# Cross-attention and a four-layer feed-forward on eight cores: the last layer's operands change places, its output leaves transposed

## The chip, the cores and the metric

One Trainium2 chip, all eight cores, float32 data (products in the fp32r format of TensorE). The batch of 32 sequences is split over the cores, four to each; the cores never talk to each other. The metric is the device time of the slowest core, in microseconds.

## What is computed

```python
def reference(x, ctx_1024, ...):                 # x (32,112,256), ctx (32,375,256)
    x = x + xattn(_layernorm(x), ctx_1024, ...)   # 16 heads of 64, softmax over 375 keys, Wo, bo
    x = x + ffn(_layernorm(x), ...)
    return x

def ffn(x):                                       # all scales are one number per output column
    h = silu(tlin(x, w1_w, w1_s)) * tlin(x, w2_w, w2_s)      # 256 -> 1024
    h = gelu(tlin(h, h1_w, h1_s))                            # 1024 -> 1024
    h = gelu(tlin(h, h2_w, h2_s))                            # 1024 -> 1024
    return tlin(h, w3_w, w3_s)                               # 1024 -> 256
# tlin(x, w, s) = einsum('bsi,oi->bso', x, w) * s, the weights w are -1, 0 or 1
```

The change touches the last line of `ffn` and the residual sum behind it.

## The kernel before

Each core owns four sequences (`E = 4`) of 112 rows (`NQ`), 448 rows in all (`ROWS`). Attention runs in eight groups of four head pairs; TensorE goes through a list of units written out by hand (`USERS`, L113 to L152), and each unit has a PSUM bank by that list. After the last group come the feed-forward's units: G and H (the two gated products), M and N (the two hidden layers, `HC = 8` units each, one per block of 128 hidden columns), and F (the last layer).

In G, H, M and N the weights are stationary and the activations move: a unit of M or N is 16 matmuls, 8 chunks `k` of the contraction by 2 parts of the activation (`a_hi` and `a_lo`, or `b_hi` and `b_lo`: a rounded head and the rest), each of 448 columns (`passes`, L889 to L893). The output stands as columns of 128 hidden units by 448 rows. ScalarE applies gelu into `full`, VectorE casts it to the head (L1547) and subtracts for the tail (L1549), and raises `hidden_ready`, for which the next layer waits, chunk by chunk.

The last layer is the other way round. `down(r, k)` (L962) has the activation of one sequence `r` stationary (112 columns) and the weights `w3_tile` moving, 256 columns; 4 sequences by 8 chunks by 2 parts are 64 matmuls:

```python
for k in range(HC // 2):
    pe.wait_ge(hidden_ready, LAST + k + 1)
    for r in range(E):
        down(r, k)
pe.wait_ge(hidden_ready, LAST + HC)
for r in range(E):
    for k in range(HC // 2, HC):
        last = down(r, k)
    last.then_inc(unit_ready, 1)
```

For each `r` VectorE then multiplies by the scales (`s3_rows`, one copy per partition, a load of its own) and adds the residual `x` (L1559, L1562), and SyncE (r = 0, 2) and ScalarE (r = 1, 3) store 112 rows of 256. ScalarE waits for all the stores at the end.

At the start SyncE issues all loads from one queue in the order of the code (L555 to L572). `first` holds the first key weights and the small vectors in one row per partition; GpSimd copies the small vectors out (L625). `x` is the sixth issue on that queue, and VectorE's statistics of it (L1261) stand behind the splitting of three weight blocks.

SBUF is laid out by hand with a running address (`sb`); the early feed-forward weights `ff_early` are the last tile.

Of the kernel before, what the change touches and what calls it, by code (L numbers as in the profile page):

```python
# [51 lines left out]
SMALL_COLS = {"lnc_w": KC, "lnc_b": KC, "lnl_w": KC, "lnl_b": KC, "s1": HC, "s2": HC, "t1": HC, "t2": HC}  # L52
# [29 lines left out]
UNITS_BEFORE_LAST_ROWS = 7  # L82
COPY, COPY_LANES = 512, 3
# [48 lines left out]
def users_of_group(t):  # L132
# [7 lines left out]
    if sums_early(t):  # L140
# [10 lines left out]
            + [("M", m) for m in range(HC - 2, HC)] + [("N", m) for m in range(HC)] + [("F", r) for r in range(E)])  # L151
# [153 lines left out]
def program(nc, io, out):  # L305
    ff_copy = nc.dram_tensor("ff_copy", [P, FF_COLS], F32, kind="Internal").ap()
    with ExitStack() as ctx:
# [29 lines left out]
        wkv_lo = sb("wkv_lo", [P, KC, 2 * INNER], F32R)  # L337
        wo_hi = sb("wo_hi", [P, PAIRS, DIM], F32R)
# [38 lines left out]
        lnc_w, lnc_b, lnl_w, lnl_b, s1, s2, t1, t2 = (smalls[:, SMALL_FIRST[n]:SMALL_FIRST[n] + SMALL_COLS[n]] for n in SMALL_COLS)  # L377
# [17 lines left out]
        early_at = place["next"]  # L395
# [27 lines left out]
        y = x1_n  # L423
# [9 lines left out]
        wo_in, bo_in, s3_in = sem("wo_in"), sem("bo_in"), sem("s3_in")  # L433
# [31 lines left out]
        scaled_rows, summed, stored = sem("scaled_rows"), sem("summed"), sem("stored")  # L465
# [50 lines left out]
        with nc.Block() as block:  # L516
            @block.sync
            def _(sp):
# [40 lines left out]
                sp.dma_start(x[:], io["x"].rearrange("e n d -> n e d")).then_inc(x_loaded, 16)  # L559
# [10 lines left out]
                sp.dma_start(s3_rows[:], io["s3"]).then_inc(s3_in, 16)  # L570
# [19 lines left out]
                for r in range(0, E, 2):  # L590
                    sp.wait_ge(summed, r + 1)
                    sp.dma_start(out[r], y[:, r, :]).then_inc(stored, 16)

            @block.gpsimd
            def _(pool):
# [30 lines left out]
                for t in range(GROUPS):  # L626
# [3 lines left out]
                    if t == 1:  # L630
                        pool.wait_ge(bo_in, 16)
                        pool.wait_ge(x_normed, E)
                        for e in range(E):
                            nc.gpsimd.tensor_tensor(x[:, e, :], x[:, e, :], bo_rows[0:NQ, :], ALU.add).then_inc(x_biased, 1)
                        pool.wait_ge(x_biased, E)

            @block.tensor
            def _(pe):
# [319 lines left out]
                def last_products(exact):  # L958
                    w_of, x_of = views(exact)
                    hidden("N", h2_tile, act_b, MIDDLE, w_of, x_of)  # L960
                    ps = [open_ff(("F", r)) for r in range(E)]

                    def down(r, k):
                        for i in range(2):
                            made = nc.tensor.matmul(ps[r][0:NQ, 0:DIM], x_of(act_a[i][:, k, r * NQ:(r + 1) * NQ]),  # L965
                                                    w_of(w3_tile[:, k, :]), start=k + i == 0, stop=k == HC - 1 and i == 1)
                        return made

                    for k in range(HC // 2):
                        pe.wait_ge(hidden_ready, LAST + k + 1)  # L970
                        for r in range(E):
                            down(r, k)
                    pe.wait_ge(hidden_ready, LAST + HC)
                    for r in range(E):
                        for k in range(HC // 2, HC):
                            last = down(r, k)
                        last.then_inc(unit_ready, 1)

                    pe.wait_ge(summed, 2)
# [48 lines left out]
            def _(act):  # L1028
# [170 lines left out]
                for r in range(1, E, 2):  # L1199
                    act.wait_ge(summed, r + 1)  # L1200
                    act.dma_start(out[r], y[:, r, :]).then_inc(stored, 16)
                act.wait_ge(stored, 16 * E)

            @block.vector
            def _(dve):
# [52 lines left out]
                def latent_stats():  # L1258
                    dve.wait_ge(x_loaded, 16)
                    for e in range(E):  # L1260
                        nc.vector.bn_stats(x_stats[0:NQ, e, :], x[:, e, :]).then_inc(x_stats_done, 1)  # L1261
# [346 lines left out]
```

## Time and profile before

| | us |
|---|---|
| median of 3 runs | 229.45 (229.26 to 230.01) |
| the profiled execution | 229.19 |
| its span on the slowest core, core 3 | 227.3 (cores: 225.3 to 227.3) |
| TensorE busy | 219.4 (96% of the span) |
| VectorE busy | 170.8 (75%) |
| ScalarE busy | 109.1 (48%) |
| granted TensorE clock | 0.997 to 1.000 on the eight cores |

The span is from the first to the last instruction of a core; the profiled execution's time is 1.9 us more than its span. TensorE is at work from 20 us almost to the end, so the question for each part of the change is what of it lies on TensorE's row, what lies behind its last matmul, and what lies before 20 us.

### The profile page before, as it was taken

The numbers are of one execution on the slowest core, as the hardware profiler recorded it, in microseconds if no ns is written. First come the engines' busy times: TensorE is split into PE (matmuls) and PEld (weight loads), VectorE is DVE, ScalarE is ACT, GpSimd is POOL, SyncE is SP. The second block draws the span as 40 slices with busy tenths as digits, with TensorE's granted clock in tenths as the row PEclk, the third lists the DMA queues.
The fourth block names the chain that finished last, engine by engine and source line by source line (L and its number), as shares of the span: only waits on it lengthen the run. The fifth ranks groups of instructions, "written<-read, shape, count | busy, mean of one in ns | idle before, by whom it ended". The sixth has DMA issues, their size and how long they took to land.

```text
span 227.3 us, 5326 instructions; the slowest of 8 cores (225.3 to 227.3 us)
## 1 busy us (share of the span) xinstructions
PE 219.4 (96%) x2184; PEld 200.7 (88%) x2184; DVE 170.8 (75%) x359; ACT 109.1 (48%) x196; POOL 15.2 (7%) x50
## 2 busy tenths in 40 slices
PE   7799999999999999999999999999999999999992
PEld 7588999898799898999998998999999989999992
DVE  2898999999956999949989869955999943332334
ACT  2478688643542745479567597236852221222100
POOL 3000600000830014000000000000000000000000
PEclk9999999999999999999999999999999999999999
DMA  6999967678874876797676720499500000000003
GB/s 121 247 347 283 274 133 156 116 140 150 155 143 110 256 216 201 203 231 178 146 146 139 168 66 3 127 265 315 223 0 0 0 3 0 0 0 3 0 0 87
DMA packets 13097, 30.40 MB, mean 134 GB/s; under 512 B 1424, under 2 KB 2960, under 8 KB 12816
## 3 DMA queue, kind: packets, MB, share of 16 engines
q1 hardware_dynamic: 12672, 29.68, 51.8%
q8 instruction: 19, 0.31, 0.6%
q10 hardware_dynamic: 400, 0.36, 0.5%
q14 instruction: 6, 0.05, 0.1%
HBM read 29.58 MB, written 11.99 MB: 183 GB/s over the span
## 4 chain that ended last, share of the span: by engine, by line
PE 90%; DVE 6%; DMA 2%; issue 1%; ACT 0%; DVEq 0%; ACTq 0%
PE banks L658 36%; PE banks L891 29%; PE banks L742 9%; PE banks L773 8%; PE banks L965 3%; DMA ctx_in<-in_ctx_dram 2%; PE banks L666 1%; PE banks L760 1%; DVE wkv_lo L1422 1%; DVE x_n L1273 1%; DVE x_stats L1261 1%; PE banks L783 1%; PE banks L792 1%; PE banks L815 0%; DVE stats L1212 0%
## 5 line engine op out<-in xcount | busy, mean ns | idle before, releaser
L1197 ACT ACTIVATE full<-banks,smalls 128x448 f32<-128x448 f32 x16 | 9.9, 635 | 37.7 <-PE banks L891 28.7
L1091 ACT ACTIVATE probs<-banks 128x672 f32<-128x672 f32 x32 | 21.0, 734 | 12.4 <-PE banks L742 12.4
L1312 DVE RECIPROCAL oT<-banks 128x448 f32<-128x448 f32 (+1 forms) x8 | 22.2, 2775 | 1.7 <-PE banks L760 1.7
L891 PE MATMUL banks<-b_lo,h 128*128 128x448 f32 x64 | 23.4, 365 | 0.0
L891 PE MATMUL banks<-b_hi,h 128*128 128x448 f32 x64 | 23.4, 365 | 0.0
L891 PE MATMUL banks<-a_hi,ff_early 128*128 128x448 f32 x64 | 23.3, 364 | 0.0
L891 PE MATMUL banks<-a_lo,ff_early 128*128 128x448 f32 x64 | 23.2, 362 | 0.0
L1046 ACT COPY keys<-banks 128x375 f32<-128x375 f32 x32 | 15.0, 472 | 16.7 <-PE banks L658 16.7
L742 PE MATMUL banks<-q_full,keys 64*64 64x112 f32 x768 | 21.7, 260 | 0.7 <-issue 0.7
L742 PEld LDWEIGHTS banks<-q_full,keys 64*64 64x64 f32 x768 | 19.1, 133 | 2.9 <-issue 1.5
L1050 ACT COPY v<-banks 128x512 f32<-128x512 f32 x24 | 14.1, 587 | 14.0 <-PE banks L658 14.0
L658 PE MATMUL banks<-ctxT_hi,wkv_hi 128*128 128x376 f32 x60 | 20.4, 339 | 0.1
L658 PE MATMUL banks<-ctxT_hi,wkv_lo 128*128 128x376 f32 x60 | 20.1, 335 | 0.0
L658 PE MATMUL banks<-ctxT_lo,wkv_hi 128*128 128x376 f32 x60 | 20.1, 335 | 0.0
L658 PE MATMUL banks<-wkv_hi,ctxT_hi 128*128 128x512 f32 x48 | 19.6, 408 | 0.0
L773 PEld LDWEIGHTS banks<-probs,v 128*64 128x64 f32 x360 | 17.4, 136 | 1.9 <-issue 1.7
L773 PE MATMUL banks<-probs,v 128*64 128x112 f32 x360 | 19.1, 261 | 0.0
L658 PE MATMUL banks<-wkv_hi,ctxT_lo 128*128 128x512 f32 x48 | 18.8, 391 | 0.0
L658 PE MATMUL banks<-wkv_lo,ctxT_hi 128*128 128x512 f32 x48 | 18.8, 391 | 0.0
L1547 DVE CAST a_hi<-full 128x448 fp32r<-128x448 f32 x8 | 3.1, 393 | 17.6 <-ACT full L1197 17.6
L1280 DVE TENSOR_SCALAR probs<-probs 128x672 f32<-128x672 f32 x32 | 14.8, 505 | 1.0 <-ACT probs L1091 0.3
L891 PE MATMUL banks<-f_hi,ff_early 128*128 128x224 f32 (+1 forms) x52 | 13.5, 297 | 0.0
(177 smaller groups left out, 491.5 us busy)
## 6 DMA issues: line engine op xcount, KB each, us to landing
ff_copy<-in_ff_dram SPq DMA_DIRECT2D x44, 256.0 KB, 5.3
ff_early<-ff_copy SPq DMA_DIRECT2D x12, 512.0 KB, 5.1
h<-ff_copy SPq DMA_DIRECT2D x8, 512.0 KB, 10.7
ctx_in<-in_ctx_dram SPq DMA_DIRECT2D x3, 384.0 KB, 13.7
raw_q<-in_wq_dram SPq DMA_DIRECT2D x4, 256.0 KB, 9.5
raw_o<-in_wo_dram SPq DMA_DIRECT2D x1, 1024.0 KB, 13.4
w<-ff_copy SPq DMA_DIRECT2D x1, 1024.0 KB, 15.8
raw_kv_K<-in_wkv_K_dram SPq DMA_DIRECT2D x3, 256.0 KB, 9.1
```

The source lines that it names most:

```text
L658: last = nc.tensor.matmul(out, a, b, start=start and n == 0, stop=stop and n == len(passes) - 1)
L742: last = nc.tensor.matmul(banks[first:first + HALF, slot_bank(g, h), c * NQ:(c + 1) * NQ], keys[rows, m, c * SP_ + first:c * SP_ + first + ...
L773: last = nc.tensor.matmul(ps[h * D:(h + 1) * D, n * NQ:(n + 1) * NQ], v[0:KEYS_IN[c], c, 2 * (g % PAIRS) + h, :], probs[0:KEYS_IN[c], g % ...
L891: made = nc.tensor.matmul(ps, w_of(w[:, k, m * P:(m + 1) * P]), x_of(part[i][:, k, cols]), start=first and i == 0, stop=last and i == 1)
L965: made = nc.tensor.matmul(ps[r][0:NQ, 0:DIM], x_of(act_a[i][:, k, r * NQ:(r + 1) * NQ]), w_of(w3_tile[:, k, :]), start=k + i == 0, stop=k ...
L1046: nc.scalar.copy(keys[:, m, 0:SK], bank(("K", e, m))[:, 0:SK]).then_inc(act_emptied, 1)
L1050: nc.scalar.copy(v[:, c, 8 * half:8 * half + 8, :], bank(("V", e, half, c))[0:SP_, :].rearrange("p (h d) -> p h d", d=D)).then_inc(act_emp ...
L1091: nc.scalar.activation(probs[:, g % PROBS].rearrange("p h c n -> p h (c n)"), banks[0:SP_, first:first + 2, 0:SC * NQ], ACT.Exp).then_inc( ...
L1197: nc.scalar.activation(full[:, m % 2, :], bank((name, m))[:, 0:ROWS], ACT.Gelu, scale=s[:, m:m + 1]).then_inc(act_emptied, 1)
L1280: nc.vector.tensor_scalar(p, p, float(np.exp(-CLIP)), float(np.exp(CLIP)), ALU.max, ALU.min).then_inc(clipped, 1)
L1312: nc.vector.reciprocal(rden[:, cols], bank(("S", t))[:, cols]).then_inc(rden_ready, 1)
L1547: nc.vector.tensor_copy(dst[0][:, m, :], full[:, m % 2, :]).then_inc(hidden_heads, 1)
```

## The change

The last layer becomes two units, one for each half `h` of the 256 output columns. The weights `w3_tile[:, k, h * 128 : h * 128 + 128]` are stationary and all 448 rows of the activation move: 2 halves by 8 chunks by 2 parts are 32 matmuls. The order is half 1 for chunks 0 to 3, half 0 whole, half 1 for chunks 4 to 7. The output stands transposed in PSUM, 128 output columns by 448 rows, and goes to DRAM so; the host turns it back (a reshape and a transpose).

The residual must be transposed too. VectorE turns it in blocks of 32 by 32 (`turn_x`, 32 instructions of 32 partitions x 4 x 32), spread behind the first six chunks of layer N. Since blocks of 32 reach past row 112, `x` gets 128 partitions and the last 32 are cleared at the start, for which SyncE waits before it loads `x`. Scale and residual are one instruction per piece (half 0 whole, half 1 in two pieces of two sequences), the scales one number per partition, taken from `smalls`; the load of `s3_rows` falls away, and the row of `first` grows from 552 to 554 numbers. `xT` lies over `x1_n`, `yT` over `wo_hi`. `ff_early` starts at the next address that is 64 modulo 128 bytes; it did so before.

```diff
-SMALL_COLS = {..., "t2": HC}
+SMALL_COLS = {..., "t2": HC, "s3": KC}
...
-            + [("M", m) for m in range(HC - 2, HC)] + [("N", m) for m in range(HC)] + [("F", r) for r in range(E)])
+            + [("M", m) for m in range(HC - 2, HC)] + [("N", m) for m in range(HC)] + [("F", h) for h in range(KC)])
...
-        x = sb("x", [NQ, E, DIM])
+        x = sb("x", [P, E, DIM])
+        x1_at = place["next"]
         x1_n = sb("x1_n", [NQ, E, DIM])
-        s3_rows = sb("s3_rows", [P, DIM])
+        (xT,), end = over(x1_at, ("xT", [P, KC, E, P], F32))
...
-        early_at = place["next"]
+        early_at = place["next"] = -(-(place["next"] - HALF_LINE) // LINE) * LINE + HALF_LINE
...
-                sp.dma_start(x[:], io["x"].rearrange("e n d -> n e d")).then_inc(x_loaded, 16)
+                sp.wait_ge(x_cleared, 1)
+                sp.dma_start(x[0:NQ], io["x"].rearrange("e n d -> n e d")).then_inc(x_loaded, 16)
...
-                sp.dma_start(s3_rows[:], io["s3"]).then_inc(s3_in, 16)
...
-                for r in range(0, E, 2):
-                    sp.wait_ge(summed, r + 1)
-                    sp.dma_start(out[r], y[:, r, :]).then_inc(stored, 16)
+                sp.wait_ge(summed, 1)
+                sp.dma_start(out[0], yT[:, 0, :]).then_inc(stored, 16)
+                sp.wait_ge(summed, 3)
+                sp.dma_start(out[1, :, HALF_ROWS:ROWS], yT[:, 1, HALF_ROWS:ROWS]).then_inc(stored, 16)
...
+                    ps = [open_ff(("F", h)) for h in range(KC)]
+
+                    def down(h, k):
+                        pe.wait_ge(hidden_ready, LAST + k + 1)
+                        return passes(ps[h][:, 0:ROWS], w3_tile, act_a, k, h, slice(0, ROWS), k == 0, k == HC - 1, w_of, x_of)
 
                     for k in range(HC // 2):
...
+                        down(1, k)
+                    for k in range(HC):
+                        last = down(0, k)
+                    last.then_inc(unit_ready, 1)
+                    for k in range(HC // 2, HC):
+                        last = down(1, k)
+                    last.then_inc(unit_ready, 1)
...
-                for r in range(1, E, 2):
-                    act.wait_ge(summed, r + 1)
-                    act.dma_start(out[r], y[:, r, :]).then_inc(stored, 16)
-                act.wait_ge(stored, 16 * E)
+                act.wait_ge(summed, 2)
+                act.dma_start(out[1, :, 0:HALF_ROWS], yT[:, 1, 0:HALF_ROWS]).then_inc(stored, 16)
+                act.wait_ge(stored, 16 * 3)
...
+                nc.vector.memset(x[P - BLOCK:P], 0.0).then_inc(x_cleared, 1)
...
+                def turn_x(turns):
+
+                    for n in turns:
+                        rows, quad = divmod(n, P // BLOCK)
+                        if n == 0:
+                            dve.wait_ge(x1_ready, E)
+                            wait_ready(dve, ("T", E - 1))
+                        cols = slice(quad * BLOCK, (quad + 1) * BLOCK)
+                        rows = slice(rows * BLOCK, (rows + 1) * BLOCK)
+                        for h in range(KC):
+                            last = nc.vector.transpose(xT[cols, h, :, rows], x[rows, :, h * P + quad * BLOCK:h * P + (quad + 1) * BLOCK])
+                        last.then_inc(x_turned, 1)
...
+                        if stage == 1:
+                            turn_x(range(TURNS)[TURNS_BEHIND * m:TURNS_BEHIND * (m + 1)])
...
-                dve.wait_ge(s3_in, 16)
-                for r in range(E):
-                    wait_ready(dve, ("F", r))
-                    nc.vector.tensor_tensor(y[:, r, :], bank(("F", r))[0:NQ, 0:DIM], s3_rows[0:NQ, :], ALU.mult
-                                            ).then_inc(dve_emptied, 1)
-                    wait_emptied(dve, ("F", r), "D")
-                    nc.vector.tensor_tensor(y[:, r, :], y[:, r, :], x[:, r, :], ALU.add).then_inc(summed, 1)
+                dve.wait_ge(x_turned, TURNS)
+                for h, batch in ((0, slice(0, E)), (1, slice(0, E // 2)), (1, slice(E // 2, E))):
+                    wait_ready(dve, ("F", h))
+                    nc.vector.scalar_tensor_tensor(
+                        out=yT[:, h, :].rearrange("p (e n) -> p e n", n=NQ)[:, batch, :],
+                        in0=bank(("F", h))[:, 0:ROWS].rearrange("p (e n) -> p e n", n=NQ)[:, batch, :], scalar=s3[:, h:h + 1],
+                        in1=xT[:, h, batch, 0:NQ], op0=ALU.mult, op1=ALU.add).then_inc(summed, 1)
```

VectorE's end, before (the last two chunks of layer N, then the last layer's rows; `x_n` is the tile `x1_n`, `s_rows` is `s3_rows`):

```order
L1547 CAST a_hi<-full 128x448 [waits act_emptied]
L1549 TENSOR_TENSOR a_lo<-full,a_hi 128x448 [waits hidden_heads]
L1559 TENSOR_TENSOR x_n<-banks,s_rows 112x256 [waits unit_ready,s3_in]
L1562 TENSOR_TENSOR x_n<-x_n,x 112x256 [waits dve_emptied]
L1559 TENSOR_TENSOR x_n<-banks,s_rows 112x256 [waits unit_ready]
```

The same place now, from the fifth chunk of layer N on:

```order
L1565 CAST a_hi<-full 128x448 [waits act_emptied]
L1567 TENSOR_TENSOR a_lo<-full,a_hi 128x448 [waits hidden_heads]
L1541 STREAM_TRANSPOSE xT<-x 32x4x32 x6
L1565 CAST a_hi<-full 128x448 [waits act_emptied]
L1567 TENSOR_TENSOR a_lo<-full,a_hi 128x448 [waits hidden_heads]
L1541 STREAM_TRANSPOSE xT<-x 32x4x32 x2
L1565 CAST a_hi<-full 128x448 [waits act_emptied]
L1567 TENSOR_TENSOR a_lo<-full,a_hi 128x448 [waits hidden_heads]
L1565 CAST a_hi<-full 128x448 [waits act_emptied]
L1567 TENSOR_TENSOR a_lo<-full,a_hi 128x448 [waits hidden_heads]
L1579 SCALAR_TENSOR_TENSOR yT<-banks,smalls,xT 128x448 [waits unit_ready,x_turned]
L1579 SCALAR_TENSOR_TENSOR yT<-banks,smalls,xT 128x224 [waits unit_ready] x2
```

Behind each of the first five chunks stand six transposes, behind the sixth two, behind the last two none; eight instructions at the end became three.

SyncE's start, before and now (the loads in the order of issue):

```order
L549 DMA raw_kv_VL<-in_wkv_VL_dram 128x1024
L559 DMA x<-in_x_dram 112x4x256
L552 DMA raw_q_107<-in_wq_dram 128x512
```

```order
L556 DMA raw_kv_VL<-in_wkv_VL_dram 128x1024
L567 DMA x<-in_x_dram 112x4x256 [waits x_cleared]
L559 DMA raw_q_107<-in_wq_dram 128x512
```

The load of `x` and all behind it now wait for VectorE's clearing; nothing else moved ahead of it.

## Rows read from the trace of the kernel before

**Rows 1.** Page: busy time by engine, and the chain that ended last.
```profile
PE 219.4 (96%) x2184; PEld 200.7 (88%) x2184; DVE 170.8 (75%) x359; ACT 109.1 (48%) x196; POOL 15.2 (7%) x50
...
PE 90%; DVE 6%; DMA 2%; issue 1%; ACT 0%; DVEq 0%; ACTq 0%
```

**Rows 2.** Chain of waits, core 3: start, us, what; its last three pieces.
```profile
215.76 7.54 PE banks L965 x64
223.32 0.43 DVE x_n L1559
223.78 0.42 DVE x_n L1562
```

**Rows 3.** Timeline, TensorE: start, length, line; layer N's last unit, F's ends.
```profile
212.15 0.36 PE L891 MATMUL banks<-b_lo,h 128*128 128x448 f32 x1
...
215.39 0.37 PE L891 MATMUL banks<-b_lo,h 128*128 128x448 f32 x1
215.60 0.28 PE L965 MATMUL banks<-w,a_hi 128*112 128x256 f32 x1
...
223.00 0.28 PE L965 MATMUL banks<-w,a_lo 128*112 128x256 f32 x1
```

**Rows 4.** Windows of core 3: us, busy (count), granted clock; layer F.
```profile
215.60:223.28 7.68, 7.68 (x65) 7.46 (x63) 3.56 (x8) 0.64 (x1) 0.00 (x0) 1.00 0.06 18
```

**Rows 5.** Timeline, VectorE in layer N: first chunk, seventh, last.
```profile
196.60 0.40 DVE L1547 CAST a_hi<-full 128x448 fp32r<-128x448 f32 x1 [5.03 <-ACT full L1197]
...
213.22 0.39 DVE L1547 CAST a_hi<-full 128x448 fp32r<-128x448 f32 x1 [2.19 <-ACT full L1197]
...
216.47 0.40 DVE L1547 CAST a_hi<-full 128x448 fp32r<-128x448 f32 x1 [2.19 <-ACT full L1197]
216.90 0.62 DVE L1549 TENSOR_TENSOR a_lo<-full,a_hi 128x448 fp32r<-128x448 f32 x1
```

**Rows 6.** Groups by line from 150 us on: one-source VectorE work of 1 and 256 columns.
```profile
L1371 DVE TENSOR_SCALAR x_n<-x,x_mv,x_rstd 112x256 f32<-112x256 f32 x1 | 0.4, 415 | 0.0
...
L286 DVE TENSOR_SCALAR x_mv<-x_mv 112x1 f32<-112x1 f32 x1 | 0.2, 154 | 0.0
```

**Rows 7.** Timeline, VectorE: the gate's product, whole and in two halves.
```profile
159.79 0.68 DVE L1522 SCALAR_TENSOR_TENSOR full<-banks,smalls,gate 128x448 f32<-128x448 f32 x1
...
161.14 0.81 DVE L1522 SCALAR_TENSOR_TENSOR full<-banks,smalls,gate 128x224 f32<-128x224 f32 x2
```

**Rows 8.** DMA issues by line: KB each, us to landing; then the last issue.
```profile
out_dram<-x_n SPq DMA_DIRECT2D x2, 112.0 KB, 2.1
out_dram<-x_n ACTq DMA_DIRECT2D x2, 112.0 KB, 2.4
...
ff_copy<-in_ff_dram SPq DMA_DIRECT2D x44, 256.0 KB, 5.3
...
224.24 0.32 ACTq L1201 DMA_DIRECT2D out_dram<-x_n  x1
```

**Rows 9.** The start: issues and landing of `x`, and who stands near it.
```profile
3.07 0.43 SPq L559 DMA_DIRECT2D x<-in_x_dram  x1
...
x<-in_x_dram SPq DMA_DIRECT2D x1, 448.0 KB, 10.0
...
0.85 0.06 DVE L1433 MEMSET mv<- 128x6 f32 x1
...
4.49 1.08 DVE L1212 BATCH_NORM_STATS2 stats<-ctx_in 128x6 f32<-128x256 f32 x3 [3.54 <-DMA ctx_in<-in_ctx_dram]
...
12.56 1.23 DVE L1422 TENSOR_TENSOR wkv_lo<-raw_kv_VL,wkv_hi 128x1024 fp32r<-128x1024 f32 x1
13.70 0.42 DVE L1261 BATCH_NORM_STATS2 x_stats<-x 112x6 f32<-112x256 f32 x1
```

**Rows 10.** Timeline, the load of `first`: ScalarE's cast, VectorE's subtraction.
```profile
7.63 0.62 ACT L1101 CAST wkv_hi<-raw_first 128x512 fp32r<-128x512 f32 x1 [4.93 <-DMA raw_first<-in_first_dram]
...
8.73 0.68 DVE L1422 TENSOR_TENSOR wkv_lo<-raw_first,wkv_hi 128x512 fp32r<-128x512 f32 x1
```

More of the change, by code:

```diff
@@ L82 @@
 UNITS_BEFORE_LAST_ROWS = 7
+BLOCK = 32
+LINE, HALF_LINE = 128, 64
+TURNS, TURNS_BEHIND = (P // BLOCK) ** 2, 3
 COPY, COPY_LANES = 512, 3
@@ L337, in program @@
         wkv_lo = sb("wkv_lo", [P, KC, 2 * INNER], F32R)
+        wo_at = place["next"]
         wo_hi = sb("wo_hi", [P, PAIRS, DIM], F32R)
@@ L371, in program @@
         v_end = place["next"]
-        x = sb("x", [NQ, E, DIM])
+        x = sb("x", [P, E, DIM])
+        x1_at = place["next"]
         x1_n = sb("x1_n", [NQ, E, DIM])
-        s3_rows = sb("s3_rows", [P, DIM])
+        (xT,), end = over(x1_at, ("xT", [P, KC, E, P], F32))
+        assert end <= place["next"]
         ident = sb("ident", [P, P])
         smalls = sb("smalls", [P, SMALLS])
-        lnc_w, lnc_b, lnl_w, lnl_b, s1, s2, t1, t2 = (smalls[:, SMALL_FIRST[n]:SMALL_FIRST[n] + SMALL_COLS[n]] for n in SMALL_COLS)
+        lnc_w, lnc_b, lnl_w, lnl_b, s1, s2, t1, t2, s3 = (smalls[:, SMALL_FIRST[n]:SMALL_FIRST[n] + SMALL_COLS[n]] for n in SMALL_COLS)
         q_w, q_b = sb("q_w", [P, KC]), sb("q_b", [P, KC])
@@ L422, in program @@
         act_b = [b_hi, b_lo]
-        y = x1_n
+        (yT,), end = over(wo_at, ("yT", [P, KC, ROWS], F32))
+        assert end <= ctx_at
         def early_part(name, chunks):
@@ L960, in last_products @@
                     hidden("N", h2_tile, act_b, MIDDLE, w_of, x_of)
[L961 to L967, printed above, removed]
-                    for k in range(HC // 2):
-                        pe.wait_ge(hidden_ready, LAST + k + 1)
-                        for r in range(E):
[L972 to L979, printed above, removed]
+                    ps = [open_ff(("F", h)) for h in range(KC)]
+                    def down(h, k):
+                        pe.wait_ge(hidden_ready, LAST + k + 1)
+                        return passes(ps[h][:, 0:ROWS], w3_tile, act_a, k, h, slice(0, ROWS), k == 0, k == HC - 1, w_of, x_of)
+                    for k in range(HC // 2):
+                        down(1, k)
[5 more added lines that the diff above has]
+                    last.then_inc(unit_ready, 1)
+                    pe.wait_ge(summed, 1)
                 pe.wait_ge(ident_set, 2)
@@ L1584 @@
         "ff": np.concatenate([chunked(a[ff + n + "_w"].T).reshape(P, -1) for n in W_COLS], 1),
-        "s3": np.broadcast_to(a[ff + "w3_s"], (P, DIM)),
     }
@@ L1603 @@
           for n, w in feeds[0].items()}
-    out = nc.dram_tensor("out_dram", [E, NQ, DIM], F32, kind="ExternalOutput").ap()
+    out = nc.dram_tensor("out_dram", [KC, P, ROWS], F32, kind="ExternalOutput").ap()
     program(nc, io, out)
     result = run_bass_kernel_spmd(nc, feeds, core_ids=list(range(CORES)))
-    return np.concatenate([result.results[c]["out_dram"] for c in range(CORES)], 0)
+    return np.concatenate([result.results[c]["out_dram"].reshape(DIM, E, NQ).transpose(1, 2, 0) for c in range(CORES)], 0)
```

21 lines of the change are left out of this document (10 added, 11 removed).

## The prediction

> **What bounds the kernel now.** I read the page's busy shares and the chain that ended last first. TensorE is busy for 219.4 of 227.3 us and makes up 90% of the chain [rows 1], so a part of the change counts in one of three places: on TensorE's row, behind its last matmul, or in the loads before it runs without a break. Next I read the end of the chain: 64 matmuls of the last layer, F, then one multiplication and one addition on VectorE [rows 2]. So both TensorE's work in F and what VectorE does behind the last matmul are on the path. The window of F shows TensorE busy for all of its 7.68 us at a granted clock of 1.00, its upper level of 2.4 GHz [rows 4]: the matmuls set the pace there, no wait does. I then timed matmuls by the distance of their starts in the timeline, since the 280 to 370 ns of a single one overlap with its neighbours. The last question was what VectorE has idle in layer N: it waits 2.19 us before each chunk [rows 5].
>
> **TensorE in F.** Removed: 64 matmuls, from the start of the first at 215.60 to the end of the last at 223.00 + 0.28 = 223.28; the 63 distances are 7.40 us, 0.1175 each [rows 3]. Added: 32 matmuls with 128 stationary and 448 moving columns. That form is in layer N already, with the same operands on either side (weights stand, activations move): 16 distances between 212.15 and 215.39 are 3.24 us, 0.2025 each [rows 3]. So F will take 31 x 0.2025 + 0.37 = 6.65 us in place of 7.68: **-1.03**. The products are the same; what is saved is what each matmul costs beside its columns: 64 x 256 = 16,384 columns become 32 x 448 = 14,336, and half as many matmuls pay for their start. Bounds: a distance of 0.1975 to 0.2075 would move the sum by 0.15 either way.
>
> By these rows a matmul of 448 columns costs 15.8 ns more than its 448 / 2.4 = 186.7 ns, and one of 256 columns 10.8 ns more than 106.7. The Trainium skill (TensorE: Matmul & The Clock Gate, "Back-to-back issue gap") gives columns / 2.4 plus 2.5 ns, 189.2 and 109.2 ns here. By that rule the matmuls saved would be 64 x 109.2 - 32 x 189.2 = 0.93 us, an estimate from the page. The trace doesn't agree with its figures, and I stay with the trace.
>
> **Waits in F.** The old code waits for chunks 0 to 3 one by one and then for all eight, at its 33rd matmul. The new code needs chunks 0 to 3 in its first 8 matmuls, 4 to 7 in the next 16; chunk 7 is needed at the 23rd, 22 x 0.2025 = 4.46 us after the start, at 220.06. It is ready at 216.90 + 0.62 = 217.52 [rows 5]: 2.5 us to spare. Nothing is added here as long as VectorE is not late.
>
> **VectorE's transposes.** 32 instructions of 32 partitions by 128 elements. The trace has none. The nearest rows are one-source instructions: 154 ns for one column, 415 ns for 256 [rows 6]; 128 columns lie half-way, and I take 0.285 us. Six of them behind a chunk are 1.7 us of 2.19 idle, so they cost **0**. The bounds: at 0.154 us it is 0.9 us, at 0.415 us 2.5 us per chunk, which makes VectorE 0.3 us later with each of five chunks; but behind the sixth stand only two, behind the last two none, where 2.19 us of idle time a chunk take back 1.5 us. Either end costs 0. ScalarE needs `full` back only two chunks later, and TensorE's banks are emptied by ScalarE, so nobody else waits on VectorE there. The Trainium skill (VectorE: DVE Perf Modes, "The three transpose paths") has 311 ns for 128 by 128 in bf16; six of those would be an estimated 1.9 us, also under the idle time. No run so far shows that figure.
>
> **Behind the last matmul.** Before: VectorE starts 0.04 after 223.28 and ends at 223.78 + 0.42 = 224.20, so 0.92 us for the last piece [rows 2]. Now: half 0 is ready 8 matmuls earlier, 1.6 us, and its one instruction takes 0.68 [rows 7]; it is over in time. Half 1 is two instructions of 224 columns, PSUM and a scalar per partition as in the gate's product, where two halves take 0.81 together [rows 7]. With the same 0.04 that is 0.85: **-0.07**. Bounds: -0.10 to +0.05, since the second operand is read here in pieces of 112.
>
> **The stores.** Before, the last store goes out at 224.24 on ScalarE's queue; a store of 112 KB lands in 2.1 to 2.4 us [rows 8]. Now the last one has 112 KB too (128 pieces of 896 bytes in place of 112 of 1,024) and goes out on SyncE's queue, behind the 224 KB of half 0. That one leaves at 215.60 + 23 x 0.2025 + 0.37 + 0.04 + 0.68 = 221.35, the last at 222.25 + 0.85 = 223.10. I take **0** for the stores. Lower bound: -0.3 (SyncE's queue is 0.3 us quicker in these rows). Upper: 256 KB took 5.3 us in the load phase [rows 8]; half 0 landing at 226.6, as late as the old kernel's last store (224.24 + 2.4 = 226.6), would give back all 1.1.
>
> **The start.** Clearing 32 partitions by 1,024 columns stands in VectorE's first gap: it begins at about 0.85 and VectorE next works at 4.49 [rows 9]. The nearest 1,024 columns are 1.23 us, the other end is a small clearing of 0.06; so it is over by 2.1 at the latest, SyncE issues `x` at 3.07 and nothing waits. If that cover were gone, all of SyncE's later loads would wait with it. `x` lands at 3.07 + 10.0 = 13.07 and is read at 13.70 [rows 9]: 0.6 us to spare. The row of `first` grows by 8 bytes; ScalarE's cast starts when it lands, at 7.63, ends at 8.25, and VectorE comes to it at 8.73 [rows 10]: 0.48 us to spare. The dropped load of the scales (128 KB, an issue behind the one of `bo`) frees about 0.5 us of SyncE's queue in a place where nobody waits: 0. `ff_early` keeps its address modulo 128, so its matmuls in G, H and M have no reason to move.
>
> **Sum.** -1.03 - 0.07 = -1.10 us against the profiled execution: 229.19 - 1.10 = 228.09. The median of the runs is 0.26 above the profiled one, so I expect a median of 229.45 - 1.10 = 228.35, rounded **228.3**.
>
> **Rivals.**
> - *The stores give it back.* Half 0's 224 KB land late, or the store behind it on the same queue does. For it: 256 KB in 5.3 us. Against: that was among other loads; here the queues are empty. The last matmul is 1 us earlier all the same, but the end comes at about the old place: 229.2, no change that can be told. Chance 0.12.
> - *VectorE becomes the bound: slower.* Transposes of t us each. If they fill all idle time, the last `a_lo` comes at 196.60 + 8 x 1.05 + 32 t = 205.0 + 32 t; TensorE then has 10 matmuls left, and F ends at 207.2 + 32 t. The wait begins to show at t = 0.47 (205.0 + 32 t = 220.06), and the whole is slower by 0.7 us from 207.2 + 32 t = 224.0, t = 0.53. At t = 0.6 F ends at 226.4, 3.1 after the old end: 229.45 + 3.1 - 0.07 = 232.5. Against: 0.6 us is more than 256 columns take in rows 6. For it: an instruction that no row shows. Chance 0.06.
> - *The start slips.* A row of 2,216 bytes lands more than 0.48 us later, or the clearing holds SyncE for over a microsecond. Then the delay is passed through VectorE's chain to TensorE; a load 30% slower (1.8 us) would cost 1.3 and give 229.7. Chance 0.04.
> - *It does not do what it says.* The order now shows 32 matmuls of 128x448 against 64 of 112x256, so this is left only as a pace other than layer N's, which is in the range.
>
> **How the numbers follow.** A measurement of this kernel can tell about 0.3%, 0.7 us, from no change, so 228.76 is the line for faster. The forecast has a chance of 0.75, with its own range 227.8 to 228.7. The rest: stores 0.12 (within 0.3%), a slipping start 0.04 and VectorE 0.06 (mostly slower), 0.03 for what I don't see. With a part of the forecast lost across the line by scatter of the runs (they spread by 0.75 us): faster 0.74, same 0.18, slower 0.08. The range reaches from 227.6, the best of all bounds (-0.15, -0.03, -0.3 and some scatter) to 229.3, which takes in the stores' case.
>
> **What would show it.** Right: 32 matmuls in F at 0.2025 apart, from first start to last end 6.65 us; no wait of TensorE in F; transposes under 0.37 us each; 0.85 us from the last matmul to the last sum; last landing about 2.1 to 2.4 us later; VectorE's first statistics of `x` still at 13.7 and TensorE's unbroken work still from 20.0. Wrong: a wait for `a_lo` in F, a landing of half 0 behind that of the last piece, other units of TensorE at a different pace, or a start that comes later.

## The result, and the profile after

| | before | changed |
|---|---|---|
| median (20 runs each, side by side) | 229.12 us | 228.63 us |
| ratio | | 0.9978, 95% interval 0.9967 to 0.9988 |
| the profiled execution | 229.19 | 228.44 |
| its spans, slowest core; mean of eight | 227.3; 226.33 | 226.6; 226.06 |

The change gives 0.5 us where 1.1 were forecast. The median lies in the range (227.6 to 229.3), but the gain of 0.22% is under the 0.3% that the prediction called faster: the case with a chance of 0.74 did not come about, and the outcome is the one that "the stores give it back" describes, by part of its mechanism. The ratio leaves out one run before and two of the changed kernel, of 254.9 to 257.1 us; the granted clock fell to 0.82 on some cores of those two.

The end of layer F on the slowest core, core 5 (timeline: start, length, line, operation), with TensorE's first and last matmul, VectorE's two sums and the three stores:

```profile
215.09 0.37 PE L899 MATMUL banks<-a_hi,w 128*128 128x448 f32 x1
...
220.23 0.68 DVE L1579 SCALAR_TENSOR_TENSOR yT<-banks,smalls,xT 128x448 f32<-128x448 f32 x1 [3.21 <-PE banks L899]
...
220.94 0.34 SPq L598 DMA_DIRECT2D out_dram<-yT  x1
...
221.38 0.36 PE L899 MATMUL banks<-a_lo,w 128*128 128x448 f32 x1
221.78 0.81 DVE L1579 SCALAR_TENSOR_TENSOR yT<-banks,smalls,xT 128x224 f32<-128x224 f32 x2 [0.87 <-PE banks L899]
222.26 0.35 ACTq L1205 DMA_DIRECT2D out_dram<-yT  x1
222.62 0.34 SPq L600 DMA_DIRECT2D out_dram<-yT  x1
```

F runs from 215.09 to 221.38 + 0.36 = 221.74: 6.65 us, and the window shows TensorE busy in all of it (the same view as [rows 4]):

```profile
215.09:221.74 6.65, 6.65 (x33) 5.82 (x31) 1.70 (x3) 0.64 (x1) 0.00 (x0) 1.00 0.00 2
```

VectorE follows 0.04 us behind and is done 0.85 us after the last matmul (221.78 + 0.81 = 222.59). The stores are another matter. This is the DMA view of the same core from 221 us to the end (40 slices: busy tenths, GB/s; then queues; then each issue's KB and microseconds to landing):

```profile
DMA  0010049986200006979820000000000000400000
GB/s 0 0 59 0 0 179 450 371 320 256 77 0 0 0 13 237 333 263 346 301 71 13 13 13 26 26 26 19 26 19 0 0 0 0 117 0 0 0 0 0
...
q8 instruction: 2, 0.03, 2.9%
q14 instruction: 1, 0.01, 0.5%
issues: line engine op xcount, KB each, median us to landing
out_dram<-yT SPq DMA_DIRECT2D x1, 224.0 KB, 2.8
out_dram<-yT ACTq DMA_DIRECT2D x1, 112.0 KB, 1.9
out_dram<-yT SPq DMA_DIRECT2D x1, 112.0 KB, 3.3
```

The last 112 KB need 3.3 us, where 112 KB took 2.1 and 2.4 before [rows 8] (the old kernel's last store by itself 2.3 us on core 3, 1.9 to 3.0 on the eight cores). The 2.8 and 1.9 us of the two other stores are too short. Each store sends one report for each of the 16 DMA engines, all to one counter, and the view gives a store the next 16 that arrive, whichever store they are of. The records of packets in the next section give 4.1 us for half 0's store and 3.4 for ScalarE's. Most of the bytes don't move slowly: behind the busy slices of the last two stores the rate falls from 240 to 350 GB/s to between 13 and 26, about a sixteenth, and stays there for over a microsecond. One DMA engine is left with work, the other fifteen have none.

There is a second loss, in layer M, which the change does not touch. Ten distances from its last unit, before (core 3):

```profile
187.05 0.36 PE L891 MATMUL banks<-a_lo,ff_early 128*128 128x448 f32 x1
...
189.05 0.36 PE L891 MATMUL banks<-a_lo,ff_early 128*128 128x448 f32 x1
```

and after (core 5):

```profile
186.93 0.37 PE L899 MATMUL banks<-a_lo,ff_early 128*128 128x448 f32 x1
...
188.95 0.36 PE L899 MATMUL banks<-a_lo,ff_early 128*128 128x448 f32 x1
```

2.00 us against 2.02. That looks like nothing, but the first 96 matmuls of M have it on every core: (last start - first start) / 95 is 0.2000 on all eight cores before and 0.2022 to 0.2023 on all eight after.

Where the time went, as the mean of the eight cores of either profile (each stage from its first matmul to the next stage's):

| stage | before | changed | difference |
|---|---|---|---|
| start to the first product of H and G | 148.43 | 148.13 | -0.30 |
| G and H | 14.30 | 14.32 | +0.02 |
| M | 25.93 | 26.20 | **+0.27** |
| N | 25.95 | 25.94 | -0.01 |
| F, to the end of the last matmul | 7.68 | 6.65 | **-1.03** |
| from there to the last store's issue | 0.95 | 0.88 | -0.08 |
| from there to the end of the span | 3.09 | 3.95 | **+0.86** |
| sum | 226.33 | 226.06 | -0.27 |

The first line may be scatter between single executions; its cause was not looked for. The old layer in another run, on another chip (b1 below), comes to the same place at 148.22. Without it the rest adds up to +0.03, nothing: what the last layer gave, its stores and layer M took back. A mean of cores is not the slowest core, and by the medians of 20 runs 0.5 us are left.

### The profile page after: what moved, and what is told of

Same layout as the page of the kernel before. It is cut to its first block, busy times and chain, and to the rows that moved or that the text cites. A ratio compares the mean times of both kernels' runs of the same rounds, so it can differ in the third digit from the quotient of the medians.

```text
span 226.6 us, 5288 instructions; the slowest of 8 cores (225.7 to 226.6 us)
## 1 busy us (share of the span) xinstructions
PE 219.6 (97%) x2152; PEld 200.0 (88%) x2152; DVE 177.7 (78%) x387; ACT 109.2 (48%) x196; POOL 15.2 (7%) x50
## 4 chain that ended last, share of the span: by engine, by line
PE 94%; DVE 2%; DMA 1%; issue 0%; DVEq 0%
PE banks L666 39%; PE banks L899 32%; PE banks L750 9%; PE banks L781 8%; DMA ctx_in<-in_ctx_dram 1%; PE banks L674 1%; PE banks L768 1%; PE banks L800 1%; PE banks L791 1%; PE banks L823 0%; DVE stats L1216 0%; PE banks L710 0%; PE banks L716 0%; PE banks L684 0%; PE banks L711 0%
## 5 line engine op out<-in xcount | busy, mean ns | idle before, releaser
L899 PE MATMUL banks<-f_lo,ff_early 128*128 128x224 f32 (+1 forms) x52 | 13.4, 296 | 0.0
```

What stands on the lines that cost most here:

```text
L899: made = nc.tensor.matmul(ps, w_of(w[:, k, m * P:(m + 1) * P]), x_of(part[i][:, k, cols]), start=first and i == 0, stop=last and i == 1)
```

## What holds the last store

In the trace's records of single DMA packets the engine that is left last had something else to do. The records name a packet's queue and not its engine; that these packets are on one engine follows from their order, one at a time, and from the one report that is missing. Core 5, in order of time:

```
221.96 - 223.64  queue q8 (instructions): one packet of 16,384 bytes, 1.68 us, on one of the 16 engines
222.67 - 223.01  15 of 16 reports of half 0's store
223.62 - 224.58  all 8 packets (1,792 bytes) that half 0's store has on the 16th engine; report 225.07
224.58 - 225.19  that engine alone: packets of 896 bytes of both last stores in turns, 75 ns a pair
225.69, 225.88  the last reports of ScalarE's store and of the last one
```

The fetch starts 1.05 us behind the sum for which TensorE waits at its end, `summed` 1 at 220.91. This wait is a part of the change that the prediction had not read, and it is not among the lines shown ahead of it:

```diff
-                    pe.wait_ge(summed, 2)
+                    pe.wait_ge(summed, 1)
```

The old code waits for `summed` 2, and there the same fetch starts at 223.36, 1.05 us behind 222.31. On the engine that has the fetch, everything that comes behind it queues up. A second fetch of the same size follows 3.1 to 4.4 us later.

The fetch was there before the change as well, at about the same distance from the last matmul's end (on the mean of eight cores it starts 0.36 us behind it before, 0.28 now). What is new is what waits behind it. From the end of the fetch to the end of the span it takes 2.38 to 2.50 us on the eight cores before and 2.96 to 3.05 on the eight cores now, however early or late the fetch is: 0.54 us more on average. The fetch itself is over 0.24 us later behind the last matmul (1.81 us and 1.57). Together that is the 0.78 by which the end lies further behind the last matmul. In the changed kernel half 0's store of 224 KB, issued 1.0 us ahead of the fetch on core 5, has its whole share of that engine behind it, 0.96 us, and the two pieces come behind that. That the 0.54 us are this share was not tested by itself; e2 and e11, which send half 0 out earlier, speak for it.

Theory: the store that meets the fetch is late, wherever the wait puts it. Rivals: the last store is late since it is the second on its own queue; since its packets are smaller or more; or since three stores overlap. The first four runs ask mainly about the rivals.

**e1, one last store:** half 1 as one sum and one store of 224 KB.

```diff
-                for h, batch in ((0, slice(0, E)), (1, slice(0, E // 2)), (1, slice(E // 2, E))):
+                for h, batch in ((0, slice(0, E)), (1, slice(0, E))):
...
-                act.dma_start(out[1, :, 0:HALF_ROWS], yT[:, 1, 0:HALF_ROWS]).then_inc(stored, 16)
+                act.dma_start(out[1], yT[:, 1, :]).then_inc(stored, 16)
```

> Half 1 gets one sum of 448 columns and one store of 224 KB on ScalarE's queue, in place of two of each. In the changed kernel the last store (112 KB, SyncE's queue, behind half 0's 224 KB of the same queue) lands 3.0 to 3.4 us after its issue on all eight cores, where the old kernel's last one took 2.2 to 2.7. Theory Q: it is late because half 0's store is still in flight in front of it on its own queue. Then the last store, alone on its queue, takes the 2.8 us that half 0's takes, and from the last matmul's end to the landing it is 0.04 + 0.68 + 0.03 + 2.8 = 3.55 us in place of 0.04 + 0.81 + 0.03 + 3.2 = 4.1: 0.5 us faster than the changed kernel. Rival S: it is late because two other stores share the DMA engines, whatever queue they are on. Then 224 KB beside the end of half 0's take 3.3 us or more and the time stays where it is.

227.66 us, 0.9958 of the kernel before (0.9942 to 0.9974). By the reports of the late engine half 0 lands in 3.5 to 4.3 us (3.9 to 4.3 in the changed kernel), the last 224 KB in 2.5 to 2.7 on five cores and 3.3 on three; from the last matmul to the end it is 4.05 to 4.26 and 4.77 to 4.83 us (4.62 to 5.09 in the changed kernel). Twice the bytes land as soon or sooner, so it is not their number. From the end of the fetch to the end of the span it is 2.57 to 2.73 us, against 2.96 to 3.05 with two last stores. The packets are twice as large here; that small ones are not the reason is shown by e2 and e6, where pieces of 896-byte packets land in 1.7 to 2.0.

**e2, half 0 first:** half 0's 16 matmuls ahead of half 1's, so that its store goes out at about 218.7.

```diff
-                    for k in range(HC // 2):
-                        down(1, k)
-                    for k in range(HC):
-                        last = down(0, k)
-                    last.then_inc(unit_ready, 1)
-                    for k in range(HC // 2, HC):
-                        last = down(1, k)
-                    last.then_inc(unit_ready, 1)
+                    for h in range(KC):
+                        for k in range(HC):
+                            last = down(h, k)
+                        last.then_inc(unit_ready, 1)
```

> Only TensorE's order in the last layer changes: half 0 whole, then half 1 whole, so half 0's store goes out 8 matmuls, 1.6 us, earlier and has landed before the last one is issued. Chunk 7 is then needed at the 15th matmul, 2.8 us after the start of the layer, and comes about 1.9 us after it: no wait of TensorE. Theory Q (its own queue is taken by half 0): the last store lands in 2.0 to 2.2 us in place of 3.2, 1.0 us faster than the changed kernel. Rival S2 (the company that hurts is ScalarE's store, issued 0.36 us ahead of it): it still takes 3.0 or more, no gain.

228.18 us, 0.998 (0.9957 to 1.0002), with runs from 226.66 to 229.57. Seven cores end 3.4 to 3.6 us behind their last matmul, the last store landing in 1.7 to 2.0; the early half 0 takes 3.5 to 4.3, about what it took before (3.9 to 4.3), but now nobody waits for it. Core 1 ends 5.33 behind, its last store in 3.7. The gain is there, and one core throws it away. `summed` 1 comes earlier here, the first fetch falls on half 0, and on core 1 the second, at 223.53, on the last store.

**e3, queues swapped:** SyncE takes the first piece of half 1, ScalarE the last.

```diff
-                sp.wait_ge(summed, 3)
-                sp.dma_start(out[1, :, HALF_ROWS:ROWS], yT[:, 1, HALF_ROWS:ROWS]).then_inc(stored, 16)
+                sp.wait_ge(summed, 2)
+                sp.dma_start(out[1, :, 0:HALF_ROWS], yT[:, 1, 0:HALF_ROWS]).then_inc(stored, 16)
...
-                act.wait_ge(summed, 2)
-                act.dma_start(out[1, :, 0:HALF_ROWS], yT[:, 1, 0:HALF_ROWS]).then_inc(stored, 16)
+                act.wait_ge(summed, 3)
+                act.dma_start(out[1, :, HALF_ROWS:ROWS], yT[:, 1, HALF_ROWS:ROWS]).then_inc(stored, 16)
```

> The two pieces of half 1 change queues: the first goes out on SyncE's, behind half 0, the last on ScalarE's, which has carried nothing. Theory Q: the last store lands in about 2.0 us; the first piece, issued 0.36 us before, now takes 3.0 to 3.4 and sets the end, so the gain is only 0.3 us. Rival S2 (the later of two stores is slow): the last one takes 3.0 or more on ScalarE's queue as well and nothing changes.

228.11 us, 0.9982 (0.9971 to 0.9993). The last piece, alone on ScalarE's queue, lands in 2.7 to 3.4 us. The view gives the piece on SyncE's queue 1.9 to 2.0, but by the late engine's reports it takes 2.9 to 3.6; on that engine the packets of both pieces end within 0.1 us of each other. A store with nothing ahead of it on its own queue is as late as one behind half 0, so the own queue is out.

**e6, both:** e2 and e3 together.

> Both together: half 0 whole first, and the last piece of half 1 on ScalarE's queue. Theory Q: half 0 has landed, neither piece has anything in front of it, both take about 2.0 us, and it is 1.0 to 1.2 us faster than the changed kernel. If the later of two stores is slow by itself (S2), it still takes 3.0.

228.02 us, 0.9983 (0.9958 to 1.0008), runs from 226.39 to 229.58. In the profiled run (226.70) all cores end 3.38 to 3.63 us behind their last matmul: both pieces of half 1, issued 0.36 us apart, land in 1.7 to 2.0, so two stores close together don't hold each other up by themselves. Its slower runs have cores with spans as long as that of core 1 of e2 (226.9 us); no trace of them is there to say why.

Now the wait itself, with TensorE's last instruction moved against the stores.

**e9, wait for the last sum:**

```diff
-                    pe.wait_ge(summed, 1)
+                    pe.wait_ge(summed, 3)
```

> The first four runs fit neither Q nor S: a store behind another one is slow on either queue, and with half 0 first two stores 0.36 us apart both land in 1.9. In the records of the DMA engines one 16 KB instruction fetch (queue q8, 0.9 to 1.9 us on one engine) starts about 1.05 us after the sum for which TensorE waits at its end (summed 1), and all that the stores put on that engine waits behind it. Theory F: this fetch makes the last store late. Here TensorE waits for the last sum (summed 3) instead, so the fetch should start 1.05 us after it, when most of the last store's data has moved: last store lands in 2.0 to 2.6 in place of 3.2, half 0's in 2.8 or less; 0.6 to 1.2 us faster than the changed kernel by the mean span of the cores. Rival C (stores close together hinder each other, the fetch is a bystander): last store still 3.0 or more, no gain.

229.82 us, 1.0042 (1.0026 to 1.0058): slower than either kernel, where I had expected faster. Half 0 lands in 2.1 to 2.2 us and ScalarE's piece in 1.7 to 1.9, both quicker than ever, and the last in 3.1 to 4.7. The fetch comes at 222.8 to 224.9, while the last store is under way (core 2, from 222.4 to the end, as above):

```profile
GB/s 347 104 12 0 0 29 295 330 407 353 128 0 0 0 0 0 0 0 0 0 0 0 0 0 0 12 6 12 12 6 0 0 0 0 0 0 0 0 0 106
...
q8 instruction: 2, 0.03, 3.7%
issues: line engine op xcount, KB each, median us to landing
out_dram<-yT ACTq DMA_DIRECT2D x1, 112.0 KB, 1.7
out_dram<-yT SPq DMA_DIRECT2D x1, 112.0 KB, 4.7
```

The other engines are done at 224.1; the last one begins its packets about 2 us later. My expectation had the fetch come too late to meet a store. The theory stands, and the time could have been worked out: 1.05 us behind the last sum is in the middle of the last store. One thing stays open: on core 0 the fetch's packet is recorded from 224.81 to 225.69, the other engines have finished the store at 223.7, and this one starts its eight packets of it at 225.67 only. What holds it in the 1.1 us ahead of the recorded fetch is not in the records; core 6 of b1 (below) shows the same.

**e10, no wait:** TensorE's end runs ahead, the fetches come at 218.2 to 218.9 and again at 221.4 to 222.8.

```diff
-                    pe.wait_ge(summed, 1)
-
```

> TensorE's wait for summed at its end is taken out (nothing it reads or writes depends on it), so its sequencer jumps as soon as its last matmuls are queued and fetches its instructions before or during the last matmuls. Theory F: the fetch is over before half 0's store or falls on its start; last store lands in 1.9 to 2.0, from the last matmul's end to the end of the span 3.5 us in place of 4.8: 1.2 us faster. If the fetch falls on half 0's store, that one takes 4 us but still lands before the others. Rival C: last store 3.0 or more, no gain.

228.31 us, 0.9982 (0.9972 to 0.9992). Half 0 lands in 2.1 to 2.2 on six cores; on the other two the second fetch is ahead of its packets on one engine. On four cores the second fetch is over 0.8 to 1.0 us behind the last store's issue; there this store lands in 2.3 to 2.5 and the end is 3.93 to 4.18 behind the last matmul. On the other four it is over 1.2 to 2.3 us behind the issue: 3.0 to 3.8, and 4.64 to 5.46.

**e11, no wait and half 0 first** (e10 and e2):

> e10 with half 0 whole before half 1. Theory F: half 0's store is out of the way and so is the fetch; last store 1.9, as in e10 or up to 0.1 us better, with less scatter between cores than the order alone had (there one core in eight took 3.7). Rival C: with the order alone stores took 1.9 on seven cores, so no difference from that.

227.54 us, 0.9956 (0.9942 to 0.997), and steady: 227.47 to 228.05. On core 0 the first fetch (218.06) is ahead of half 0's packets and the second (221.12) behind its landing. The view from 217.5 to 221.2 holds both fetches and half 0's store:

```profile
q8 instruction: 2, 0.03, 4.0%
q14 instruction: 1, 0.01, 0.8%
issues: line engine op xcount, KB each, median us to landing
out_dram<-yT SPq DMA_DIRECT2D x1, 224.0 KB, 2.1
```

The second fetch is over at most 1.0 us behind the last store's issue on all cores. The last stores land in 1.9 to 2.5 and the end is 3.57 to 4.12 us behind the last matmul, mean 3.91 against 4.82 in the changed kernel. Against e10 on the same chip it is 0.77 us.

**b1, the old last layer with no wait** (the kernel before, less `pe.wait_ge(summed, 2)`):

> The old kernel with TensorE's wait (there for summed 2) taken out, nothing else. Its own fetch starts at 1.05 us after summed 2 too, between its third and its last store. Theory F: last store 1.9 to 2.1 in place of 2.2 to 2.7, and from the last matmul's end to the end 3.5 in place of 4.05 (3.6 to 4.7): 0.3 to 0.6 us faster than the old kernel; and then e10 is faster than this one by the 1.1 us of matmuls and sums, the whole of what was forecast for the change. Rival C: no difference from the old kernel.

229.75 us, 1.0051 (1.0035 to 1.0068): slower, where I had expected faster. Six cores do what I said, 3.52 to 3.59 us from the last matmul to the end (4.04 on average with the wait). Cores 6 and 7 take 5.7 and 5.5: the second fetch, at 224.3 and 224.0, has the last store's packets on its engine behind it, and the metric is the slowest core. Removing the wait is thus worth something only with stores that leave room for both fetches. That is the point the forecasts of e9 and b1 missed.

## Where the operands lie

These runs share a third chip; the kernel before has 228.20 us there. My expectations took the spacing 0.2000 for the changed kernel's M too; over 96 matmuls it is 0.2022. So the expectations' "0.2000 at 64 modulo 128" was wrong for the kernel they start from.

**e4, `ff_early` at 0 modulo 128:**

```diff
-        early_at = place["next"] = -(-(place["next"] - HALF_LINE) // LINE) * LINE + HALF_LINE
+        early_at = place["next"] = -(-place["next"] // LINE) * LINE
```

> The changed kernel, with ff_early starting at 0 modulo 128 bytes instead of 64; nothing else differs. Theory A (address): in the changed kernel's trace, matmuls of 448 columns follow each other every 0.2000 us where their standing weights start at 64 modulo 128 bytes (M, ff_early) and every 0.2025 us where they start at 0 (N, F); so the matmuls of the layers that read ff_early here, 128 and more of them in M alone, go to 0.2025, M's 128 take 0.3 us more, and the time is 0.3 to 0.5 us above the changed kernel's. Theory B: the two spacings belong to the layer (which operand, which bank, which other engines run beside it) and not to the address; then M stays at 0.2000 and the time is the changed kernel's within 0.1 us.

**e5, everything 64 bytes further up:**

```diff
-        place = {"next": base}
+        place = {"next": base + HALF_LINE}
```

> The changed kernel, with every buffer that started at 0 modulo 128 bytes moved up by 64, the standing weights of N and F among them. Theory A (address): N's 128 matmuls and F's 32 go from 0.2025 to 0.2000 us each, 0.4 us less in all, and the time is 0.3 to 0.5 us below the changed kernel's (about 228.1 where that one takes 228.6); other stages may move too, since their operands move as well, and the windows of each stage will tell. Theory B (the layer, not the address): no spacing changes and the time is the changed kernel's within 0.1 us.

**e13, e11 with everything 64 bytes further up:**

> The three edits together: TensorE does not wait ahead of its end (so the instruction fetches lie ahead of the last stores), half 0's products come whole before half 1's (so half 0's store starts early), and every buffer is 64 bytes further up. The first two without the third gave 0.9956 of the kernel before, -1.0 us. If the address theory holds the three give 0.3 to 0.5 us more, 0.994 to 0.9935 of the kernel before (-1.3 to -1.5 us); if not, 0.9956 again.

e4: 228.82 us, 1.0028 (1.0011 to 1.0044). e5: 228.69, 1.0026 (1.001 to 1.0041). e13: 228.29, 1.0006 (0.9996 to 1.0017), where e11 had 0.9956. None is faster, and the theory that 64 modulo 128 makes a matmul fast has fallen: with all operands there M goes at 0.2027 and N stays at 0.2027. The distances of the profiled runs, each worked out from a stage's first and last start, with the start addresses in bytes modulo 256 (weights, activations). The addresses count from the start of the area that the kernel lays out by hand; no trace shows where that area starts:

| kernels | M's addresses | M (first 96) | N (128) |
|---|---|---|---|
| before, b1 | 192, 0 | 0.2000 | 0.2027 |
| changed, e1, e2, e3, e6, e7, e9, e10, e11 | 64, 0 | 0.2022 to 0.2023 | 0.2027 |
| e4 | 0, 0 | 0.2027, one core 0.2067 | 0.2027, four cores 0.2067 |
| e5, e13 | 64, 64 | 0.2027, two of 16 cores 0.2067 | 0.2027, four of 16 cores 0.2067 |

Within a row all cores agree to 0.0002, apart from those at 0.2067. So M's pace goes with the addresses, but modulo 256 and not 128: the changed kernel's `ff_early` keeps 64 modulo 128 and moves from 192 to 64 modulo 256, since it starts 896 bytes lower. The rows would fit as well if the distance between the two starts counts: it is 192, 64, 0 and 0 for M, and 0 for every N, which goes at 0.2027. Only e4 was an edit of that address alone (0.2022 to 0.2027 or more on every core). That putting `ff_early` back at 192 modulo 256 would return the 0.27 us was not tried; it rests on the first two rows, whose kernels differ in more than the address.

The pace of 0.2067 has no such explanation. It appears in the three kernels of the last two rows alone (none of 88 cores of the other profiles has it), covers whole stages, and the granted clock is no reason: core 0 of e4 has 0.2067 in N, (214.63 - 188.38) / 127, at a clock of 1.00:

```profile
188.38 0.37 PE L899 MATMUL banks<-b_hi,h 128*128 128x448 f32 x1
...
214.63 0.37 PE L899 MATMUL banks<-b_lo,h 128*128 128x448 f32 x1
```

```profile
188.00:214.00 26.00, 26.00 (x127) 23.62 (x126) 16.00 (x48) 4.98 (x8) 0.00 (x0) 1.00 0.00 1
```

On such a core N is 0.5 us longer, and that is about the loss of e4 and e5: their slowest cores are 227.14 and 226.98 us on average, those of e7 beside them 226.20. In e4 N's own operands had not moved. What sets a core on this pace stays open.

**e7, every transpose twice**, the first into a spare buffer:

```diff
+                            nc.vector.transpose(spare[cols, h, :, rows], x[rows, :, h * P + quad * BLOCK:h * P + (quad + 1) * BLOCK])
                             last = nc.vector.transpose(xT[cols, h, :, rows], x[rows, :, h * P + quad * BLOCK:h * P + (quad + 1) * BLOCK])
```

> The changed kernel with each of the 32 transposes of x done twice, the first time into a spare buffer that nobody reads. They took 0.258 us each in a row in layer N (1.55 us per six) and left VectorE idle for 1.65 us ahead of chunk 6 and 2.19 ahead of chunk 7. My reading: they cost nothing because of that slack; doubled, VectorE has 8 x 1.06 + 64 x 0.258 = 25.0 us of work from 196.1 on, chunk 7's a_lo is ready at 221.1 and not 217.0, F's 23rd matmul (needed at 219.5) waits for it, and ten matmuls and the tail come behind: last matmul's end at 223.3 instead of 221.7, time 1.4 to 1.8 us above the changed kernel's. Rival: the transposes already press on layer N through the banks, so single ones already cost something; then the doubled ones delay N's own matmuls as well, and the time rises by over 3 us. Other rival: another engine's read of x beside them sets their pace, and the second copy is nearly free: under 0.5 us.

228.07 us, 0.9991 (0.9978 to 1.0004), F still 6.65 us with no wait on any core: I had expected 1.4 to 1.8 us more. The last chunk on core 0:

```profile
217.03 0.39 DVE L1566 CAST a_hi<-full 128x448 fp32r<-128x448 f32 x1
217.46 0.62 DVE L1568 TENSOR_TENSOR a_lo<-full,a_hi 128x448 fp32r<-128x448 f32 x1
```

It is ready at 218.08, and F, which began at 214.02, needs it at 214.02 + 22 x 0.2026 = 218.48. Twelve transposes took 2.7 us and not 3.1, 0.23 each and not 0.26, and that decided it. It fits with 0.4 us to spare; single ones have 2.5 (below). So the rivals of this run have fallen as well: nothing of N waits, and the second copy is not free (twelve transposes take 2.7 us where six took 1.55), it uses up slack.

## Why the prediction was right where it was, and where it failed

- **TensorE in F, -1.03:** right, 6.65 us on every core, 0.2028 apart. The distance read in layer N carried over with the form. By the formula that the Trainium skill gives for the gap of a single matmul by itself (TensorE: Matmul & The Clock Gate, "Back-to-back issue gap") the estimate was -0.93; the trace doesn't agree, it shows 0.2028 us where the formula gives 0.1892.
- **Waits in F, 0:** right. `a_lo` of chunk 7 is ready at 216.39 + 0.62 = 217.01, needed at 219.55.
- **Transposes, 0.285 us each, at no cost:** right in cost; they take 0.256 to 0.308 us, and 1.55 for six in a row, where 1.7 was forecast. The idle time was not where I put it. TensorE's chunks come 3.24 us apart, but the first one reaches VectorE at 196.10, 2.8 later than that pace counted back from the last (215.96) would have it. So VectorE works without a break through the fifth chunk, 2.5 to 2.7 us for each, and only then has the slack:

```profile
206.63 0.39 DVE L1565 CAST a_hi<-full 128x448 fp32r<-128x448 f32 x1
207.06 0.63 DVE L1567 TENSOR_TENSOR a_lo<-full,a_hi 128x448 fp32r<-128x448 f32 x1
207.72 1.57 DVE L1541 STREAM_TRANSPOSE xT<-x 32x128 f32<-32x128 f32 x6
209.48 0.39 DVE L1565 CAST a_hi<-full 128x448 fp32r<-128x448 f32 x1 [0.19 <-ACT full L1202]
...
212.72 0.40 DVE L1565 CAST a_hi<-full 128x448 fp32r<-128x448 f32 x1 [1.65 <-ACT full L1202]
```

- **Behind the last matmul, -0.07:** right, 0.85 us for the pieces; -0.08 to the last issue.
- **The stores, 0, between -0.3 and +1.1:** this term was mis-sized. It is +0.86. The last landing was to come 2.1 to 2.4 us after its issue and came after 3.0 to 3.4. The rival named the outcome and half of the way to it: half 0's store does land late, 3.9 to 4.3 us after its issue, but not after 5.3 and not for its size (in e9, where this fetch comes later, the same store takes 2.1 to 2.2), and its queue does not matter (e3). What makes it and the pieces late is a fetch of instructions on one DMA engine. TensorE's last wait decides when that comes (e9, e10, e11); the changed wait kept it where it had been beside the last matmul, and the 224 KB store put more behind it.
- **`ff_early` at no cost:** this step failed too, +0.27 in M. I argued from the address modulo 128, and the traces go with the addresses modulo 256. Among the things that would prove me wrong the prediction named "other units of TensorE at a different pace"; that is what came.
- **The start, 0:** right for the load of `x`; what the -0.30 ahead of G and H is stays open. `x` is cleared from 1.14 to 2.05, SyncE issues it at 3.06 as before:

```profile
1.14 0.91 DVE L1437 MEMSET x<- 32x1024 f32 x1 [0.27 <-issue]
...
3.06 0.44 SPq L567 DMA_DIRECT2D x<-in_x_dram  x1
```

Best of the runs is e11, by its ratio 1.0 us under the kernel before on its chip; the changed kernel is 0.5 under on another chip, and the two did not run side by side.

## What to carry to other kernels

- The distance between matmuls of the same form, read from a long stretch, forecasts a rebuilt stage to 0.01 us. What was saved there has still to get out: a kernel's last microseconds belong to its last store, and one late DMA engine of sixteen makes a store late.
- A wait at the end of an engine's program does more than order things: it sets when instructions are fetched. Look in the DMA view for instruction queues near the last stores, keep the fetches where a store has time, keep large stores from standing behind them at the end, and count each core, since the slowest one is the time.
- When a layout shifts, compare the pace of stages that were not edited over a hundred matmuls, not two. Here 1% on a stage of 26 us undid a quarter of the gain.

## What the runs showed of the hardware that I had not expected

- A fetch of 16,384 bytes of instructions is recorded on one DMA engine for 0.9 to 2.6 us, and that engine's share of the stores in flight moves only behind it. In the kernels before and after, the span ends a fixed time behind the fetch, 2.4 to 2.5 and 3.0 to 3.05 us.
- It starts 0.9 to 1.25 us after the sum for which TensorE waits last on 70 of the 80 cores of the kernels that have the wait, and 1.6 to 2.5 on the other ten; a second one comes 3.05 to 5.2 us after the first.
- Where one of the 16 engines is late, the landing that the profile gives a store can be of another one: 1.9 us in the view, 3.4 by the late engine's report.
- Matmuls of 448 columns follow each other in 0.2000, 0.2022, 0.2027 or 0.2067 us at a granted clock of 1.00, by where operands lie and, for the last, by something that differs from core to core.
- Transposes of 32 x 128 numbers of 4 bytes follow each other in 0.26 us, and in 0.23 when each is done twice.
